# Second graph layer: the softmax denominators come from a column of ones in the product's moving operand

**Profiler page.** The page is one execution under the profiler, slowest core; times in us unless marked ns, Lnnn a source line. Parts: engine busy times, 40 slices in busy tenths (PEclk is TensorE's granted clock), DMA queues, the critical chain, the costliest instruction groups (busy, mean ns, idle before and its releaser), DMA issues.

```text
span 1020.0 us, 17247 instructions
## 1 busy us (share of the span) xinstructions
PE 854.2 (84%) x6825; PEld 583.7 (57%) x6825; DVE 771.5 (76%) x1546; ACT 622.4 (61%) x932; POOL 57.4 (6%) x31
## 2 busy tenths in 40 slices
PE   4699778996799959998789977899779995999566
PEld 3345566465754748446674566646575474844465
DVE  3579757896588955989469984799748896598945
ACT  5474378823878158862588536883387815886066
POOL 3001000020000200002000010002000020000200
PEclk9599879998899979999699997999879998999878
DMA  8500430006100070002500034000610007000000
GB/s 247 124 2 1 101 86 11 12 20 138 30 11 12 22 165 1 11 12 58 129 12 11 1 92 95 12 12 10 141 37 12 12 22 166 1 12 12 1 1 21
DMA packets 32159, 47.77 MB, mean 47 GB/s; under 512 B 5456, under 2 KB 22864, under 8 KB 32080
## 3 DMA queue, kind: packets, MB, share of 16 engines
q1 hardware_dynamic: 31216, 46.48, 18.4%
q10 hardware_dynamic: 864, 0.20, 0.2%
HBM read 8.92 MB, written 4.19 MB: 13 GB/s over the span
## 4 chain that ended last, share of the span: by engine, by line
PE 58%; DVE 20%; ACT 11%; issue 7%; SPq 2%; DMA 1%; ACTq 0%; DVEq 0%
PE ps L557 10%; PE ps_rest L588 9%; PE ps_u L577 9%; PE ps L696 7%; PE ps_u L642 6%; ACT p_sb L451 5%; PE ps_u L706 5%; PE ps L627 5%; DVE p_sb L793 5%; DVE stats L816 3%; PE ps_rest L672 2%; SPq L269 2%; ACT p_sb L405 2%; DVE p_sb L917 2%; DVE p_sb L886 2%
## 5 line engine op out<-in xcount | busy, mean ns | idle before, releaser
L793 DVE SCALAR_TENSOR_TENSOR p_sb<-p_sb,clip_t 128x1024 f32<-128x1024 f32 x184 | 217.3, 1221 | 18.4 <-ACT p_sb L405 18.4
L405 ACT ACTIVATE p_sb<-ps 128x1024 f32<-128x1024 f32 x184 | 183.0, 1026 | 44.5 <-PE ps L557 43.5
L557 PE MATMUL ps<-q_st,k_st 128*128 128x512 f32 x512 | 162.6, 433 | 21.7 <-ACT p_sb L405 8.7
L557 PEld LDWEIGHTS ps<-q_st,k_st 128*128 128x128 f32 x512 | 86.0, 192 | 110.7 <-ACT p_sb L405 53.2
L696 PE MATMUL ps<-ident,p_sb 128*128 128x128 f32 x512 | 82.6, 313 | 64.6 <-ACT p_sb L451 39.6
L706 PE MATMUL ps_u<-u_sb,p_sb 128*128 128x128 f32 x1024 | 136.4, 291 | 0.0
L917 DVE COPY p_sb<-ps 128x512 f32<-128x512 f32 x64 | 44.3, 692 | 118.0 <-PE ps L696 118.0
L706 PEld LDWEIGHTS ps_u<-u_sb,p_sb 128*128 128x128 f32 x1024 | 131.9, 208 | 0.6
L588 PE MATMUL ps_rest<-p_sb,one_hot 128*32 128x256 f32 x1472 | 124.9, 383 | 0.0
L577 PE MATMUL ps_u<-p_sb,v_sb 128*32 128x512 f32 x736 | 122.4, 597 | 0.0
L394 ACT ACTIVATE u_sb<-ps_u 128x512 f32<-128x512 f32 x128 | 76.5, 598 | 67.2 <-PE ps_u L577 67.2
(11 more groups left out here) (101 smaller groups left out, 1118.4 us busy)
## 6 DMA issues: line engine op xcount, KB each, us to landing
q_st<-u_sb SPq DMA_DIRECT2D x128, 128.0 KB, 2.3
k_st<-u_sb SPq DMA_DIRECT2D x128, 128.0 KB, 2.4
x_sb<-in_x SPq DMA_DIRECT2D x8, 512.0 KB, 4.1
out_dram<-u_sb SPq DMA_DIRECT2D x16, 256.0 KB, 2.3
u_sb<-in_adj SPq DMA_DIRECT2D x4, 512.0 KB, 8.0
p_sb<-in_adj SPq DMA_DIRECT2D x4, 512.0 KB, 9.5
xT<-in_L_gnn_Wq SPq DMA_DIRECT2D x1, 64.0 KB, 4.5
xT<-in_L_gnn_Wk SPq DMA_DIRECT2D x1, 64.0 KB, 4.4
```

The costliest lines, as they stand in the source:

```text
L405: act.activation(slot(g), ps[g % 2][:], ACT.Exp, scale=SCALE).then_inc(exp_ready, 1)
L557: mm = pe.matmul(ps[g % 2][:, s], k_st[:, h, j * P:(j + 1) * P], q_st[:, h, s], start=True, stop=True)
L793: dve.scalar_tensor_tensor(out=slot(g), in0=slot(g), scalar=LO, in1=clip_t[:, j, :], op0=ALU.max, op1=ALU.min).then_inc(probs_ready, 1)
```

**Timings so far.**

| what | value |
|---|---|
| time, median of 3 runs | 1022.78 us (1020.46 to 1023.15) |
| the profiled execution: its time, its span | 1021.95 us, 1020.0 us |
| TensorE (PE) busy | 854.2 us, 84% |
| VectorE (DVE) busy | 771.5 us, 76% |
| ScalarE (ACT) busy | 622.4 us, 61% |
| mean granted TensorE clock | 0.924 of full speed |
| second layer's product, L706 | 1024 matmuls, 136.4 us busy |
| second layer's exponential, L451 | 64, 73.5 us busy |

**Computes.**

```python
Wh = jnp.matmul(h, W)                                   # (8, 1024, 128)
e = jnp.matmul(Wh, a[:D]) + jnp.swapaxes(jnp.matmul(Wh, a[D:]), 1, 2)
e = jnp.where(e > 0, e, 0.2 * e)                        # leaky relu
e = jnp.where((adj > 0)[None, :, :], e, -jnp.inf)
alpha_w = jax.nn.softmax(e, axis=-1)                    # (8, 1024, 1024)
h_prime = jnp.matmul(alpha_w, Wh)
out = jax.nn.elu(h_prime)
```

**Patch.**

`wh` becomes `whx`, eight blocks of 128 columns with a 129th column of ones behind each. The product's moving operand is a whole block, so column 128 of its result is the row sum of the exponentials. Result blocks in PSUM are 129 wide and used in rotation, three to a bank. The exponential loses its accumulator. The reciprocal reads column 128 of the product in PSUM: it now waits for the product (`h_ps`) in place of the exponential (`exp1_ready`), and it stands one step later in VectorE's stream, with tile t-2 in step t and tile 6 behind the last save.

```diff
@@ -112,10 +112,10 @@
         rstd_col = sb("rstd_col", [P, NT])
         s_col = sb("s_col", [P, NT])
         row_max = sb("row_max", [P, NT])
+        whx = sb("whx", [P, NT, F + 1])
         low_max = sb("low_max", [P, NT])
         neg_max = sb("neg_max", [P, NT])
         shift_col = sb("shift_col", [P, NT])
-        den = sb("den", [P, NT])
         den_inv = sb("den_inv", [P, NT])
 
         q_hi = u_sb[:, 0, :].bitcast(F32R)
@@ -129,7 +129,6 @@
         w_nat = [xT[:, n * F:(n + 1) * F] for n in range(4)] + [w1_nat[:]]
         w1_t = e_sb[:, 0, 0:F]
         x1T = u_sb[:, 4, :]
-        wh = u_sb[:, 5, :]
 
         def slot(g):
 
@@ -164,7 +163,7 @@
 
         def h_block(t):
 
-            return ps_u[:, t % 2 * HALF + t // 2 * P:t % 2 * HALF + (t // 2 + 1) * P]
+            return ps_u[:, t % 2 * HALF + t // 2 % 3 * (F + 1):t % 2 * HALF + (t // 2 % 3 + 1) * (F + 1)]
 
         chunk_sums = (ps_sum[:, 0:NQ], ps_small[:, 0:NQ])
 
@@ -311,6 +310,7 @@
                                    pattern=[[-1, P]], channel_multiplier=1).then_inc(ident_ready, 1)
             pool.memset(eps_col[:], LN_EPS).then_inc(consts, 1)
             pool.memset(lo_col[:], LO).then_inc(consts, 1)
+            pool.memset(whx[:, :, F:F + 1], 1.0).then_inc(consts, 1)
             pool.memset(one_col[:], 1.0).then_inc(consts, 1)
             pool.memset(one_hot[:], 0.0).then_inc(memsets, 1)
             pool.memset(sel_flat, 0.0).then_inc(memsets, 1)
@@ -436,7 +436,7 @@
                     act.wait_ge(x1T_ps, i * 2 + half + 1)
                     act.activation(x1T[:, s], ps_u[:, s], ACT.Copy).then_inc(x1T_ready, 1)
                 act.wait_ge(wh_ps, i + 1)
-                act.activation(wh, ps[1][:], ACT.Copy).then_inc(wh_ready, 1)
+                act.activation(whx[:, :, 0:F], ps[1][:].rearrange("p (t f) -> p t f", f=F), ACT.Copy).then_inc(wh_ready, 1)
 
                 act.wait_ge(s_ready, i + 1)
 
@@ -448,8 +448,8 @@
                 def exp1(t):
                     act.wait_ge(neg_ready, i * NT + t + 1)
                     act.wait_ge(leaky, i * NT + t + 1)
-                    act.activation(z_slot(t), z_slot(t), ACT.Exp, bias=neg_max[:, t:t + 1],
-                                   accum_out=den[:, t:t + 1]).then_inc(exp1_ready, 1)
+                    act.activation(z_slot(t), z_slot(t), ACT.Exp, bias=neg_max[:, t:t + 1]
+                                   ).then_inc(exp1_ready, 1)
 
                 def save_pT(t):
                     act.wait_ge(pT_ps, i * NT + t + 1)
@@ -473,15 +473,15 @@
                     b = slice(n * P, (n + 1) * P)
                     act.wait_ge(inv_ready, i * NT + n + 1)
                     act.wait_ge(h_ps, i * NT + n + 1)
-                    act.activation(h_exp[:, b], h_block(n), ACT.Exp, scale=den_inv[:, n:n + 1])
-                    act.activation(h1[:, b], h_block(n), ACT.Identity, bias=one_col[:],
+                    act.activation(h_exp[:, b], h_block(n)[:, 0:F], ACT.Exp, scale=den_inv[:, n:n + 1])
+                    act.activation(h1[:, b], h_block(n)[:, 0:F], ACT.Identity, bias=one_col[:],
                                    scale=den_inv[:, n:n + 1]).then_inc(elu_ready, 1)
                 elif step == "rstd":
                     rstd_of(i * 4 + 3 + n, slice(n * NT // 2, (n + 1) * NT // 2))
 
             save_xT(0)
 
-            act.wait_ge(consts, 5)
+            act.wait_ge(consts, 6)
             act.activation(sel[:].rearrange("p k m -> p (k m)"),
                            sel_flat.rearrange("p a c -> p (a c)"), ACT.Copy).then_inc(sel_ready, 1)
             act.wait_ge(b_loaded, 7 * 16)
@@ -704,7 +704,7 @@
                         pe.wait_ge(elu_ready, i * NT + t - 1)
                     for c in range(NT):
                         mm = pe.matmul(h_block(t), t_slot(t)[:, c * P:(c + 1) * P],
-                                       wh[:, c * P:(c + 1) * P], start=(c == 0), stop=(c == NT - 1))
+                                       whx[:, c, :], start=(c == 0), stop=(c == NT - 1))
                     mm.then_inc(h_ps, 1)
 
                 pe.wait_ge(s_ready, i + 1)
@@ -742,7 +742,7 @@
 
             pe.matmul(ps_small[:, P:2 * P], bias_col[:, 2:3].broadcast_to([P, P]), w_t[:, 3, :],
                       start=True, stop=True).then_inc(wa_ps, 1)
-            pe.wait_ge(consts, 5)
+            pe.wait_ge(consts, 6)
             first_layer(0, False)
             for i in range(B - 1):
                 layers(i, False)
@@ -919,8 +919,8 @@
                 def end(step, n):
                     half_tiles = slice(n * NT // 2, (n + 1) * NT // 2)
                     if step == "den":
-                        dve.wait_ge(exp1_ready, i * NT + n + 1)
-                        dve.reciprocal(den_inv[:, n:n + 1], den[:, n:n + 1]).then_inc(inv_ready, 1)
+                        dve.wait_ge(h_ps, i * NT + n + 1)
+                        dve.reciprocal(den_inv[:, n:n + 1], h_block(n)[:, F:F + 1]).then_inc(inv_ready, 1)
                     elif step == "join":
 
                         b = slice(n * 2 * P, (n + 1) * 2 * P)
@@ -954,7 +954,8 @@
                         in1=s_col[:, t:t + 1], op0=ALU.mult, op1=ALU.subtract))
                     if t:
                         save_pT(t - 1)
-                        end("den", t - 1)
+                        if t >= 2:
+                            end("den", t - 2)
                     need(step)
                     dve.scalar_tensor_tensor(out=neg_max[:, t:t + 1], in0=low_max[:, t:t + 1],
                                              scalar=NEG_SLOPE, in1=low_max[:, t:t + 1],
@@ -962,6 +963,7 @@
                     if t in (5, 7):
                         end("join", (t - 5) // 2)
                 save_pT(NT - 1)
+                end("den", NT - 2)
                 end("stats", 0)
                 end("variance", 0)
                 end("out", 0)
```

**After the run.**

| | before | after |
|---|---|---|
| median, 4 runs each | 1021.64 us (1020.46 to 1023.15) | 1076.28 us (1074.04 to 1077.75) |
| span of the profiled execution | 1020.0 us | 1073.6 us |
| mean granted TensorE clock | 0.924 | 0.932 |
| TensorE busy | 854.2 us | 854.0 us |
| ScalarE busy | 622.4 us | 618.5 us |

What follows compares the result with a forecast made beforehand. It took the loop exponential, turn, product, inverse and shift as the bound, 4.18 us a step. Terms 1.8 + 3.6 - 0.2 + 0.6 = 5.8 us a batch, 46 us in eight, gave 1069 us, range 1058 to 1081.

Steps and rivals of the forecast that it cites:

- The saving: Between exponential and turn: the accumulator's readout leaves the loop, so exponential to turn falls from 1.30 to 1.10 us.
- The small instructions: Inverse and shift on VectorE, between the product and the next exponential, put at about 0.18 us.
- The first steps: First two steps with the wait; product partly at half clock, exp(3) already waiting behind it: together 1.8 us more.
- The last four steps: Last four of a tile row's six waiting steps: 4.18 us each, 0.90 more a step, 3.6 us in all.
- The 0.2 us said to come back behind the last turn: Behind a batch's last turn: 0.2 us come back, subtracted from the batch's added cost.
- The end: After the last turn: tile 6's inverse delays the statistics by over 1 us, 0.6 us counted into the next batch.
- The rival named ahead of the result: Middle steps: full ScalarE sets 3.28 us and hides the wait; readouts' 0.2 us come off 64 times, 1010 us; little chance.
- The fear that more idle time would bring the half clock back: On TensorE: more idle time could bring back the half clock, a risk on the upper side; no size given.

**Why the prediction was right, and where its sizes were off.**

**The cause.** The changed kernel is slower because the inverse of tile t-2, which now waits for the product, stands in VectorE's stream ahead of the shift (`neg_max`) for which the exponential of tile t waits. (A step below runs from turn to turn, turn(t) being TensorE's transposes of tile t.) A product of 1.80 us that had run beside a save of 0.69 us and an exponential thereby came into the loop of every step from t = 2, and a step of 3.28 us became one of 4.38 us. With these two instructions exchanged and all else of the change kept, the kernel took 1024.27 us in place of 1076.28. With this order and wait alone in the kernel before, it took 1090.52 us, where the kernel before took 1020.98. With the ones column and the product of 129 columns, but the inverse taken from the accumulator at its old place, it took 1023.35 us, a difference that cannot be told from none.

**The direction and the mechanism** were foreseen: exponential, turn, product, inverse and shift in series, at 1069 us with a range of 1058 to 1081. The measured median is 1076.28 us. The steps came out longer than forecast, 4.38 us for 4.18, so the increment over the 3.28 us of before was 1.10 us for 0.90, for two reasons of 0.10 us each:

- *The saving was sized too large.* The forecast took the readout's whole 0.2 us off the way from the exponential to the turn (1.30 to 1.10 us). The trace of after has 1.20 (159.70 to 160.90), and the kernel before with the accumulator left out and every denominator a constant has the same 1.20, steps of 3.18 us, and 1016.3 us for 1020.42 in all. The forecast let the readout start when the exponential was done. The rows of before already had it otherwise: the exponential runs from 155.70 to 156.85, the readout from 156.75 to 156.94, so it ends only 0.09 us behind the exponential, and only 0.10 us comes off.
- *The small instructions were sized too small.* For inverse and shift, from the product's end to the exponential's start, the forecast put about 0.18 us. That was the distance from the save's end to the exponential's start, 0.16 us, and the inverse starts 0.08 us before the save's end there (158.73 for 158.81). Behind a real wait they take 159.70 - 159.41 = 0.29 us.

**The first steps**, from turn(0) to turn(3), were put at 1.8 us more; the first batch shows 2.23. The same two causes would account for it: three exponentials save 0.1 us less each than forecast, and two waits have 0.1 us more behind them, 0.5 us together. This sum is worked out and was not tried by itself, and the 1.8 us was an estimate whose working the forecast did not give, so part of its closeness may be luck. The forecast had the first product only partly at half clock; in the first batch it ran wholly so (3.43 us before, 3.45 after, for 1.80 at full clock).

**The last four steps**, from turn(3) to turn(7), were put at 3.6 us and take 4.41, four times the 0.20 us of the two causes.

**The 0.2 us said to come back behind the last turn** are not in the trace: each tile's readout lies ahead of its turn, and the last one's was in the step's 0.90 us already. This step of the forecast was a double count.

**The end** behind turn(7), the delay of the statistics, was put at 0.6 us and takes 0.36: 11.35 us for 10.99. The statistics do start 1.3 us later (3.00 us after turn(7) in place of 1.74), but most of that hides under the next batch's scores. Over the seven batches that have a next one, the time from turn(7) to the next turn(0) grew by 1.1 us in all, so that even 0.36 us is more than the average. Only the last batch, with nothing to hide it, shows it whole: from turn(7) to the start of the last group of the output 10.92 us in place of 9.67. This was the one cost that was taken too large.

Together the forecast was 1.8 + 3.6 - 0.2 + 0.6 = 5.8 us a batch, the first batch shows 2.23 + 4.41 + 0.36 = 7.00, and the mean period grew by 6.7. The one cost taken too large made up for a part of those taken too small, and the total, 46 us for 54.6 measured, stayed in a range that reached 12 us above its middle value of 1069.

**The rival named ahead of the result**, that ScalarE, which is full in these steps, sets the 3.28 us and hides the wait, did not come true, but its premise did. ScalarE is busy for 13.11 of the 13.11 us between turn(3) and turn(7) before. Two limits met there at 3.28 us, as these rows are read: ScalarE's own work, and the loop through TensorE and VectorE. Leaving out the readout shortens both: the steps came to 3.18 us and the kernel gained 4 us. The new loop is longer than ScalarE's work: ScalarE stands idle for 1.10 us ahead of each exponential, where in these steps it had no idle time before. The fear that more idle time would bring the half clock back did not come true either: the granted clock was 1.00 from turn(3) to turn(7), though TensorE was busy for only 11.52 of 17.52 us. Nor does the clock at the start of a batch explain the loss. The first turn ran at half clock in six of eight batches before and in five after, and the first product, from its first matmul's start to its last one's end, comes to 27.4 us in eight batches before and 28.0 after.

**What to carry to other kernels.**

Moving a small operation to another producer moves its wait, and on an engine that works in order the wait belongs to everything behind it: ask what stands behind the instruction in its stream, and place it after what feeds the critical loop, even where the two are independent. Here the order of two instructions of some 0.15 us was worth about 51 us (1024.27 us for 1076.28, each beside its own runs of the kernel before). Before paying for a change that removes an accumulator's readout, price the readout in the loop, by when what waits for it starts, with the readout and without, and not by its own duration: 0.10 us here, not 0.19. And when a small operation goes from behind a long one to behind a real wait, count its whole length and the handover.

**What the runs showed of the hardware that was not expected.**

- ScalarE's exponential with an accumulator hands on at 1.30 us after its start, without at 1.20, although the readout is a row of 0.19 us. An inverse of 128x1 has 0.17 us from PSUM and 0.15 from SBUF.
- In the kernel before, the first product of a batch ran wholly at half clock in one batch (3.43 us) and partly in the next (2.23 us); in the changed kernel it took 3.45 us in both. From the first turn's first transpose to the last turn's last, a batch takes 25.8 to 27.0 us before and 32.4 to 33.6 us after: over 1 us of difference between batches of one execution, as much as the loss in one step, and of the size of the 1.22 us between these two products. The chain of waits in the second batch, before:

```profile
260.62 1.97 PE ps L696 x8
262.59 2.23 PE ps_u L706 x16
```

and after:

```profile
265.47 1.97 PE ps L696 x8
267.44 3.45 PE ps_u L706 x16
```

- With the order and wait of the change alone in the kernel before, the inverse has two semaphore waits in the source and started 0.09 to 0.10 us after the product's end. In the changed kernel it has a single wait and started after 0.03 us. Whether the second wait costs this was not tried by itself.
